# Moving fourteen row stores of a token routing out of a state-space loop on GpSimd, and routing's steps forward

**Profiler page.** How to read it: one execution, slowest core, us unless ns; L and a number is a source line. 1 busy time by engine, 2 the same in 40 slices (tenths; PEclk the granted TensorE clock), 3 DMA queues, 4 the chain that set the end, 5 groups by cost and what they waited for, 6 DMA issues and landing times. The chain is left out here.

```text
span 2569.8 us, 34895 instructions
## 1 busy us (share of the span) xinstructions
PE 2128.3 (83%) x10642; PEld 1527.3 (59%) x10642; DVE 1967.2 (77%) x2692; ACT 1371.7 (53%) x2333; POOL 1330.0 (52%) x953
## 2 busy tenths in 40 slices
PE   2699999999976788788888888766599999999991
PEld 1578777787742233333333333332499999999991
DVE  6654566444536999989999999999498888888882
ACT  1322233322346766666666666743377777677760
POOL 1102222022224999999999999996024333433331
PEclk8899999999987999999999999999799999999996
DMA  8010011100121213131313131321466666666746
GB/s 263 17 42 16 25 41 41 41 25 16 41 74 59 103 62 113 66 109 74 113 60 116 61 112 62 105 82 66 173 226 220 208 230 233 217 210 227 236 138 206
DMA packets 117336, 290.84 MB, mean 113 GB/s; under 512 B 20788, under 2 KB 93892, under 8 KB 98452
## 3 DMA queue, kind: packets, MB, share of 16 engines
q1 hardware_dynamic: 102964, 271.31, 30.0%
q0 software_dynamic: 14304, 18.75, 3.6%
HBM read 239.21 MB, written 50.82 MB: 113 GB/s over the span
## 5 line engine op out<-in xcount | busy, mean ns | idle before, releaser
L1058 POOL TENSOR_TENSOR m_work<-m_ux,m_bb 128x1024 f32<-128x1024 f32 x256 | 601.7, 2370 | 37.3 <-DVE m_ux L1317 18.8
L1434 PE MATMUL m_y<-m_work,m_ident 128*128 128x512 f32 x1024 | 498.2, 609 | 1.5 <-DVE m_work L1347 1.5
L1204 ACT ACTIVATE m_da<-m_dl,m_A 128x512 f32<-128x512 f32 x512 | 347.9, 685 | 278.3 <-DVE m_hh L1339 277.5
L1748 PE MATMUL e_h<-e_xTh,e_w1h 128*128 128x256 f32 x1248 | 353.3, 283 | 17.1 <-DVE e_xTl L1684 17.1
L1748 PE MATMUL e_h<-e_xTl,e_w1h 128*128 128x256 f32 x1248 | 349.4, 280 | 0.0
L1748 PE MATMUL e_h<-e_xTh,e_w1l 128*128 128x256 f32 x1248 | 349.2, 280 | 0.0
L1347 DVE TENSOR_TENSOR m_work<-m_hh,m_cb 128x1024 f32<-128x1024 f32 x256 | 312.7, 1222 | 37.7 <-PE m_cb L1408 13.7
L1339 DVE TENSOR_TENSOR_SCAN m_hh<-m_da,m_carry,m_work 128x512 f32<-128x512 f32 x256 | 313.8, 1267 | 11.5 <-POOL m_work L1058 11.5
L1339 DVE TENSOR_TENSOR_SCAN m_hh<-m_da,m_work 128x512 f32<-128x512 f32 x256 | 298.4, 1207 | 14.7 <-POOL m_work L1058 14.5
L1434 PEld LDWEIGHTS m_y<-m_work,m_ident 128*128 128x128 f32 x1024 | 198.8, 194 | 161.8 <-issue 149.8
L281 POOL TENSOR_TENSOR small<-mv,eps_ln 128x4 f32<-128x4 f32 x17 | 3.4, 199 | 551.8 <-DVE mv L399 551.8
(11 more groups left out here) (263 smaller groups left out, 4755.9 us busy)
## 6 DMA issues: line engine op xcount, KB each, us to landing
e_w<-in_w SPq DMA_DIRECT2D x39, 2048.0 KB, 7.5
m_bb<-scratch_bT SPq DMA_DIRECT2D x64, 1024.0 KB, 4.6
e_w<-in_w SPq DMA_DIRECT2D x39, 1024.0 KB, 10.0
scratch_rec<-x1p SPq DMA_DIRECT2D x39, 260.0 KB, 8.1
e_xg<-scratch_rec SPq DMA_DIRECT2D x39, 260.0 KB, 2.7
e_b<-in_b SPq DMA_DIRECT2D x39, 128.0 KB, 3.0
xt<-in_x SPq DMA_DIRECT2D x9, 512.0 KB, 5.4
xres<-in_x SPq DMA_DIRECT2D x8, 512.0 KB, 4.8
```

The costliest lines, as they stand in the source:

```text
L1058: pool.tensor_tensor(bx[:, u % NB], ux[q % 2][:, cols], slot.to_broadcast([P, HALF, T]), ALU.mult).then_inc(s_bx, 1)
L1204: act.activation(da[d % NA][:], dl[q % 2][:, e], ACT.Exp, scale=A[:, at:at + 1]).then_inc(s_exp, 1)
L1434: last = mm(y[:, i], ident[:], hc[:, u % 4, i], start=False, stop=(n % NST == NST - 1))
L1748: last = mm(hbank[m % HR][:, j], w[i][:, k, cols], x[i][:, k], start=(p == 0 and k == 0 and j == 0), stop=(p == 2 and k == KD - 1 and j == 1),
```

**Starting point.**

| what | value |
|---|---|
| time, median of 3 (lowest to highest) | 2570.66 us (2567.91 to 2570.71) |
| the profiled execution: its time, its span | 2571.51 us, 2569.8 us |
| state-space stage begins (its first load is issued) | 738.32 us |
| routing's TensorE products (L1418, L1419) | start 768.39 us, end 770.27 us |
| routing's last step on VectorE (L1303) | 784.83 us |
| VectorE's last preparation product (L1317): first of its two, at 806.18 us | 1.22 us long |
| last row store is issued | 1791.9 us |
| stretch 1066 to 1187 us (one chunk): busy DVE, POOL, PE, ACT | 110.46, 113.44, 99.53, 83.28 us of 121 |

**Reference program.**

```python
def _L1_attn_ref(...):            # state-space mixer
    def step(h, inp):
        xt, dt, bt, ct = inp
        h = jnp.exp(dt[:, :, None] * A) * h + (dt * xt)[:, :, None] * bt[:, None, :]
        y = jnp.einsum('ben,bn->be', h, ct)
        return (h, y)
...
def _L1_ffn_ref(x, ...):          # experts
    gate_logits = jnp.einsum('bsd,de->bse', x, gate_w) + gate_b
    weights, indices = jax.lax.top_k(gate_logits, TOP_K)
    weights = jax.nn.softmax(weights, axis=-1)
...
    xn = _layernorm(x, axis=-1)
    x = x + _L1_attn_ref(xn, ...) + _L1_ffn_ref(xn, ...)
```

**Change tried.**

`PRE = 14` row stores (7 row groups of two) are issued by GpSimd before its first input product instead of inside the loop; the other 50 follow every fifth half step instead of the 64 every fourth. The sync queue loads row groups 0 and 1 as soon as routing is done, ahead of two other transfers, groups 2 to 7 after the first B loads, and the rest at places that follow the new spacing. Routing's exponential on ScalarE is issued after the second input projection, and its TensorE products after the fourth, some 16 places earlier in those engines' programs. The arithmetic is the same.

```diff
--- before.py
+++ after.py
@@ -760,6 +760,7 @@
     STEPS = NCH * NU
     C0 = DR + NST
     AHEAD = 3
+    PRE = 14
 
     ahead = {2 * k: g for k, g in enumerate(("SK0", "SK1", "SK2", "SK3", "O0", "O1", None, "BD", "DT0", "DT1", "DT2", "DT3",
                                              "IN0", "IN1", "IN2", "IN3")) if g}
@@ -925,20 +926,29 @@
                 at = T + p * T + 2 * j * P
                 sp.dma_start(dram["mo"][at:at + 2 * P, :].rearrange("(s p) d -> p s d", p=P), mo[:]).then_inc(mo_out, 16)
 
-            load_xr(1)
-            store_b(0)
             sp.wait_ge(s_d, D_STEPS)
             sp.dma_start(dram["ext"], ext).then_inc(s_out, 16)
             sp.dma_start(dram["tex"], tex).then_inc(s_out, 16)
             sp.wait_ge(s_out, 32)
             load_rows(0)
             load_rows(1)
+            load_xr(1)
+            store_b(0)
             load_b(0)
             load_b(1)
+            for j in range(2, PRE // TOPK + 1):
+                load_rows(j)
+            def more_rows(at):
+
+                for j in range(PRE // TOPK + 1, NJ):
+                    first = 5 * (TOPK * j - PRE) + 2
+                    if at + 8 <= first < at + 16:
+                        load_rows(j)
+
             for q in range(NCH):
                 load_b(8 * q + 2)
                 load_b(8 * q + 3)
-                load_rows(SUB * q + 2)
+                more_rows(32 * q + 0)
                 if q + 2 < NCH:
                     load_xr(q + 2)
                 load_b(8 * q + 4)
@@ -946,15 +956,15 @@
                     store_rows(q - 1, 0)
                     store_rows(q - 1, 1)
                 load_b(8 * q + 5)
-                load_rows(SUB * q + 3)
+                more_rows(32 * q + 8)
                 if q + 1 < NCH:
                     store_b(q + 1)
                 load_b(8 * q + 6)
                 load_b(8 * q + 7)
-                load_rows(SUB * q + 4)
+                more_rows(32 * q + 16)
                 load_b(8 * q + 8)
                 load_b(8 * q + 9)
-                load_rows(SUB * q + 5)
+                more_rows(32 * q + 24)
             store_rows(NCH - 1, 0)
             store_rows(NCH - 1, 1)
             sp.wait_ge(mo_out, 32 * NCH)
@@ -993,7 +1003,7 @@
                 pool.wait_ge(s_cv, (q + 2) * KE)
                 if q >= 0:
                     pool.wait_ge(s_bx, min(q * NU + n + AHEAD + 1, STEPS))
-                    stores = [a // TOPK % 2 for a in range((q * NU + n + 2) // 4)]
+                    stores = [a // TOPK % 2 for a in range(PRE + (q * NU + n + 3) // 5)]
                     for i in range(2):
                         if i in stores:
                             pool.wait_ge(picks_out[i], 16 * stores.count(i))
@@ -1068,13 +1078,15 @@
                                         rows[:, j % 2, :], None).then_inc(picks_out[j % 2], 16)
 
             pool.wait_ge(s_d, D_STEPS)
+            for a in range(PRE):
+                spread_rows(a)
             for u in range(AHEAD):
                 inputs(u)
             for u in range(STEPS):
                 if u + AHEAD < STEPS:
                     inputs(u + AHEAD)
-                if u % 4 == 2:
-                    spread_rows(u // 4)
+                if u % 5 == 2 and PRE + u // 5 < NPICK:
+                    spread_rows(PRE + u // 5)
                 extra(u // NU, u % NU)
             for i in range(2):
                 pool.wait_ge(picks_out[i], 16 * NPICK // 2)
@@ -1221,7 +1233,7 @@
                         decay(u, 1)
                     continue
                 extra(q, n)
-                if (q, n) == (-1, 9):
+                if (q, n) == (-2, 28):
                     act.wait_ge(s_d, 2 * NJ + 1)
                     act.activation(ex[:, 1], ex[:, 0], ACT.Exp).then_inc(s_ex, 1)
             for u in range(STEPS):
@@ -1411,7 +1423,7 @@
                 if (q, n) == (-1, 24):
                     spread(0)
                 pieces(q, n)
-                if (q, n) == (-1, 6):
+                if (q, n) == (-2, 30):
                     pe.wait_ge(s_c0, 6)
                     pe.wait_ge(s_d, 2 * NJ + 1 + 1 + 1)
                     r = oh.rearrange("p a e -> p (a e)")
```

**Estimate beforehand.** VectorE was taken to set the loop's pace, with GpSimd nearly as full. About 3 us gained at the start plus 3 us at chunk boundaries made about 6 us, to 2564.5 us; range 2557 to 2571 us.

**Outcome.** The edit hardly moved the run time (-0.32%).

| what | before | after |
|---|---|---|
| time, median of 17 runs (lowest to highest) | 2571.19 us (2567.91 to 2574.81) | 2562.71 us (2559.64 to 2568.52) |
| span of the profiled execution | 2569.8 us | 2560.0 us |
| first load of the stage issued | 738.32 us | 739.98 us |
| from there to the first scan | 79.99 us | 80.66 us |
| first scan to start of the last C product (the loop) | 989.46 us | 978.91 us |

The kernel became faster: ratio 0.9968, 95% interval 0.9961 to 0.9976. In the profiled executions the difference of 9.8 us splits into +1.66 us ahead of the stage and -1.58 us behind it, where no instruction was changed, +0.67 us in the preparation, and -10.55 us in the loop. So the whole gain is in the loop.

A forecast was written before the change was run, and what follows sets the result against it.

The forecast's parts named there:

- VectorE sets the pace and only its waits matter: Loop: VectorE needs about 3.56 us a half step and waits for GpSimd only 26.0 us; most freed GpSimd time gains nothing.
- Three stores between GpSimd's wait for ScalarE and VectorE's last wait, one less at three of seven boundaries, 3 us: Chunk boundaries: stores at 30, 2 and 6 become two or three; 3 x 1.16, about 3 us gained.
- Start of the loop, 3 us gained: Before the first scan: undisturbed VectorE products outweigh a later first input and routing's delay; net about 3 us gained.
- the time of GpSimd's first input: End of preparation: after seven store pairs the first input comes about 4 us later than 807.63 us, near 812 us.
- The store rounds: Preparation: with two row buffers each pair must land and be loaded again, some 7 us a round.
- Their start: Preparation: the store rounds start at 789 us; the seventh pair ends three rounds later, near 812 us.
- its 6 us back: VectorE's last three preparation products, undisturbed by GpSimd's inputs, take 1.22 instead of 3.25 us each, giving 6 us back.
- Routing's products ahead of the skip projections: Preparation: routing's products, put before the skip projections, delay it by about 1 us.
- The earlier routing: Preparation: routing moved forward was given no gain of its own, only a delay of about 1 us.
- The way to the other side: Start: buffer rounds take 10 us, first scan at 823 us, no GpSimd lead in chunk 0; 2576 us; slower had chance 0.10.

**Why the forecast came out close although both of its terms were off.**

The forecast was 2564.5 us, 6 us less than before, as 3 us at the start of the loop and 3 us in it. Measured were 2562.71 us, 8.5 us less; in the profiled executions, 9.8 us apart, this is a loss of 0.7 us at the start and a gain of 10.6 us in the loop. That the total came close is luck: both terms were off, to opposite sides.

**Main cause of the measured gain.** With stores every fifth half step GpSimd has six or seven of them a chunk instead of eight, and fewer fall in the stretch at the start of a chunk in which VectorE, which sets the pace, waits for GpSimd's inputs. These waits fell from 26.0 to 21.1 us, and VectorE's waits for TensorE's broadcast from 13.7 to 8.9 us. With the 14 stores still ahead of the loop but the others every fourth half step, the first five chunks took 619.1 us, as before (618.8 us); with every fifth they took 612.5 us. The place counts far more than the number: with all 64 stores in the loop at half steps 14 to 25 the kernel took 2547.82 us, 24 us less than before in the profiled loops, and at half steps 0 to 14 it took 2592.46 us, 20 us more in the loop.

**VectorE sets the pace and only its waits matter: right.** A store costs GpSimd 1.16 us. Leaving out the 50 stores of the loop, with the loads of their rows, made the loop only 19.7 us shorter, 0.39 us a store.

**Three stores between GpSimd's wait for ScalarE and VectorE's last wait, one less at three of seven boundaries, 3 us: right in kind, wrong in size.** This is the first step that failed: the loop gained 10.6 us. Two things were missing.
- The stretch is longer than was read. VectorE waited for GpSimd ahead of the scans of half steps 6, 8, 11 and 14 in most chunks, so a store at half step 10 delays it too: four stores (30, 2, 6, 10) stood in the stretch, where the forecast counted three. With every fifth half step three are left at five of the seven chunk boundaries, and VectorE waits behind four of these five. Four stores of 1.16 us are 4.6 us, and its waits for GpSimd fell by 4.9 us.
- VectorE also waited 4.8 us less for TensorE, a term that the forecast put at nothing. 6.5 us of these waits stood at half step 16 of four chunks, and there TensorE's granted clock had fallen: in the third chunk TensorE stood idle for 2.28 instead of 1.47 us behind a wait of VectorE for GpSimd, its next four products took 2.96 instead of 1.88 us, the mean granted clock was 0.79 of 2.4 GHz, and VectorE waited 1.67 us for the broadcast. In the new kernel none of the four is there; two others, 3.5 us, are new at half step 10, also behind a lowered clock. In this loop, in all eight kernels measured, each of the 60 waits of VectorE for TensorE's broadcast of over 1 us ended within 4.4 us behind a stretch at half clock.

That the waits for GpSimd are what lowers the clock is not shown. Two chunks with the same wait of 0.7 us at half step 14 kept a clock of 1.00 and had no wait for TensorE, and 0.9 of the 4.8 us lie in the first chunk, where VectorE waits for no input behind its first scan. Nor do the sums go together. Six loops with stores at different places have VectorE's waits for GpSimd at 36.6, 26.0, 21.9, 21.1, 14.6 and 4.8 us, and those for TensorE at 23.1, 13.7, 13.9, 8.9, 15.5 and 13.2 us. So this half of the gain is measured, and its cause is open beyond the clock.

A landing wait worked against the gain. GpSimd's small products at half steps 17 and 21 wait for every store so far to land, and the new spacing puts some stores just ahead of them: 5.7 + 5.3 = 11.0 us of GpSimd's time that the kernel before did not lose. With all 64 stores in the loop at half steps 15 to 25 this was 18.7 us, and moving the stores away from the two products made that loop 13 us shorter.

**Start of the loop, 3 us gained: wrong, 0.7 us lost.** This is the second step that failed. The term that was mis-sized is the time of GpSimd's first input. (The 0.7 us by itself is within what the preparation differs by from execution to execution, 79.99 to 82.22 us in four kernels with the old one; the missing gain is not, as shown below.)
- The store rounds: two row buffers, so each buffer must land and be loaded again. Forecast 7 us a round; the pairs began at 792.95, 801.17, 808.16 and 815.05 us, rounds of 8.2, 7.0 and 6.9 us. That was right.
- Their start was forecast at 789 us and came at 792.95 us: of these 4 us the stage itself began 1.7 us later in this execution, the load of its rows came about 0.9 us later, and the stretch from the first projection to the SiLU took 1.0 us more (31.00 instead of 29.99 us). The sum also left out the length of the seventh pair: 815.05 to 818.2 us. The first input product began at 818.27 us where the forecast had 812 us.
- VectorE did get its 6 us back: three products of 3.25 us each became 1.22 us when GpSimd's products no longer ran beside them. It then waited 4.54 us for the first input. From the SiLU to the first scan the new kernel takes 41.42 us instead of 42.63 us, 1.2 us less where 4 us were expected. This gain is clear of the noise: the three kernels with the stores ahead of the loop have 41.11 to 41.42 us, the five without them 42.41 to 43.02 us.
- Routing's products ahead of the skip projections were put at 1 us. The stretch that they stand in was 1.0 us longer, but this does not show it to be theirs: the stretch took 29.99, 30.32, 30.35 and 32.12 us in the four kernels with routing where it was, and 31.00, 31.00, 32.75 and 32.80 us in the four with routing moved.
- The preparation in sum is 0.9 + 1.0 - 1.2, or 0.7 us longer. The 0.9 us (load to first projection, 8.24 instead of 7.37 us) shows in the profiles of all three kernels whose sync queue loads the rows of 14 stores ahead of the loop (8.24 to 8.41 us against 7.34 to 7.65 us in the five others); why is open.

The Trainium skill, "GPSIMD Engine Reference", section 1. Specifications, says that GpSimd shares its SBUF interfaces with VectorE and contends with VectorE instructions that have two SBUF inputs. The products with both inputs in SBUF agree (3.25 against 1.22 us); row stores issued at the same time did not slow them (1.22 us at 814.88 us).

**The earlier routing: right that it buys no time by itself.** With routing alone moved forward and all stores in place the kernel took 2572.38 us, ratio 0.9995 (0.9986 to 1.0005). It serves to have the slots and rows ready ahead of the loop.

**The way to the other side** (rounds of 10 us, no lead in the first chunk) did not happen: the first chunk took 118.1 us after the change and 119.0 us before, though its first input came late.

The two misses of the sum, 3.7 us at the start and 7.6 us in the loop, had opposite signs, so the total hides a good part of them.

**What to carry to other kernels.**

When a side engine carries bursts of work, the cost of one more instruction on it is read half step by half step: full price (at times more, through what follows) between its last own wait and the last wait of the engine that sets the pace, and little elsewhere. Before taking work out of a loop, try moving it within the loop: here all eight stores a chunk placed behind half step 13 gave 24 us, while fourteen stores taken out and the rest spaced wider gave 8.5 us. Look also for waits on "everything so far has landed": a transfer issued just ahead of one is paid with its landing time.

**What was not expected of the hardware.**

- In a loop in which TensorE is busy for 99.53 of 121 us, idle times of 1.81 and 2.28 us stood ahead of a stretch at half clock in the third chunk, and the engine that sets the pace then waited 1.67 us for a broadcast of TensorE. The mean granted clock was 0.81 over half steps 14 to 16 of four chunks of the kernel before and 1.00 in all chunks of the kernel after. Which idle times lower the clock was not settled.
- Indirect stores in a row on GpSimd were 0.30 us apart when nothing stood between them; most took 0.96 us, the longest 1.88 us. In the loop the gap was 0.15 us.
- Five GpSimd products took 15.27 us beside VectorE's SBUF products and 11.59 us when VectorE scanned from PSUM and SBUF: both engines lose when they meet, 3.25 against 1.22 us on VectorE's side.
